# Gated cross-attention and quantised feed-forward: another order in the pipelined step, a last step of its own, and a rearranged seam

## The edit

Nothing of the arithmetic changes. In a step, VectorE does the outer taps of the second tile ahead of `quantise1`. V has three buffers. The absolute sums of the two weights are made by ScalarE in halves over steps 1 to 4, and each weight gets a mean and a scale of its own (w2's in step 4). Steps 14 and 15: step 14 gets 4 matmuls that keep TensorE busy, and step 15 is written out for each engine (`last_step`), with tiles 18 and 19 elsewhere in it, and GpSimd's `round1` behind its scaling. In the seam GpSimd scales tiles 20 and 22 too, ScalarE copies them to `raw` for it, and the order on every engine is another, with more matmuls that keep TensorE busy; `project_down(0)` comes ahead of the last `int_transpose`. In the loop over v, y_transposes 12 to 15 come one turn later (at v = 9 to 11), and so do token scales 12 to 15.

```diff
-OPENED.update({LAST - 4: [LAST, LAST + 1], LAST - 3: [LAST + 2], LAST - 2: [LAST + 3]})
+OPENED.update({LAST - 3: [LAST, LAST + 1], LAST - 2: [LAST + 2], LAST - 1: [LAST + 3]})
...
-        V = [sb(f"V{i}", [P, NH * ROW]) for i in range(2)]
+        V = [sb(f"V{i}", [P, NH * ROW]) for i in range(VB)]
...
-            return T % 2 == 0 and T < FIRST_LATE
+            return T % 2 == 0 and T < FOLDED
 
         def gp_tiles(T):
-            return (min(T, FIRST_LATE) + 1) // 2
+            return (min(T, FOLDED) + 1) // 2
...
             for s in range(NB):
                 if seq(s - 2):
                     norm2(s - 2)
-                    round1(s - 2)
+                    if s < NB - 1:
+                        round1(s - 2)
                 for T in TILES.get(s, ()):
                     if on_gp(T):
                         dequantise(T)
+                if s == NB - 1:
+                    round1(s - 2)
...
             gp.wait_ge(deq_done, 1)
             norm2(NB - 2)
+            dequantise(20)
             quantise2(0)
             round1(NB - 2)
+            dequantise(22)
             norm2(NB - 1)
             quantise2(1)
             round1(NB - 1)
...
-                if s == NB - 1:
-                    y_transpose(0)
+                else:
+                    pe.wait_ge(v_done, NB)
+                    keep_busy(4, ps_k)
+                row_stage(b, 1)
+
+            def last_step():
+                b, a, d = NB - 1, NB - 2, NB - 3
+                T, U_ = TILES[b]
+                project_out(d)
+                hidden(T, LAST)
+                weigh(a)
+                max_transpose(b)
+                int_transpose(d - 1, T)
+                unweighted_transpose(a)
+                row_stage(b, 0)
+                y_transpose(0)
+                hidden(U_, LAST)
+                att_transpose(a)
                 row_stage(b, 1)
 
             def y_transpose(v):
...
@@ -681,21 +710,30 @@
             project_out(NB - 2)
             int_transpose(NB - 3, 20)
             weigh(NB - 1)
-            hidden(20, NB - 2)
+            hidden(20, LAST)
             y_transpose(1)
             unweighted_transpose(NB - 1)
-            hidden(21, NB - 2)
+            y_transpose(2)
+            hidden(21, LAST)
+            pe.wait_ge(x1_done, NB - 1)
+            keep_busy(3, ps_xT)
             att_transpose(NB - 1)
-            y_transpose(2)
+            pe.wait_ge(att_done, NB)
+            keep_busy(2, ps_av)
             project_out(NB - 1)
-            hidden(22, NB - 2)
+            keep_busy(3, ps_av)
+            hidden(22, LAST)
+            y_transpose(3)
             int_transpose(NB - 2, 23)
+            keep_busy(12, ps_av)
+            hidden(23, LAST)
             zq_transpose(0)
-            y_transpose(3)
-            hidden(23, NB - 2)
+            keep_busy(2, ps_av)
+            project_down(0)
             int_transpose(NB - 1, 24)
             for v in range(NB):
-                project_down(v)
+                if v > 0:
+                    project_down(v)
                 if v + 1 < NB:
                     zq_transpose(v + 1)
                 if v in LATE:
...
-                wait(act, av_ready, NG * (n - 1))
-                act.activation(V[n % 2][:, :].rearrange("p (h w) -> p h w", w=ROW)[:, :, 0:DH],
...
                 if seq(a):
                     att_copy(a)
-                if s == NB - 1:
-                    middle_tap(18)
                 if seq(n + 1):
                     k_copy(n + 1)
+
+            def last_step():
+                b, a, d = NB - 1, NB - 2, NB - 3
+                before, now = TILES[b - 1], TILES[b]
+                exponent(a, 1)
+                middle_tap(before[0])
+                raw_copy(now[0])
+                u_copy(a)
+                middle_tap(before[1])
+                int_copy(d - 1)
+                exponent(b, 0)
+                middle_tap(now[0])
+                att_copy(a)
+                exponent(b, 1)
 
...
 
             act.activation(scratch[:, :], ones[:, 0:1], ACT.Silu)
             act.wait_ge(w2q_done, PIECES)
-            act.wait_ge(w1q_done, PIECES)
             u_copy(NB - 1)
+            raw_copy(20)
             silu(0)
+            middle_tap(19)
             int_copy(NB - 3)
+            silu(1)
             middle_tap(20)
             att_copy(NB - 1)
-            silu(1)
+            silu(2)
+            raw_copy(22)
             middle_tap(21)
-            silu(2)
+            int_copy(NB - 2)
+            silu(3)
             middle_tap(22)
-            int_copy(NB - 2)
             quantised_copy(0)
-            silu(3)
+            int_copy(NB - 1)
             middle_tap(23)
-            int_copy(NB - 1)
             for v in range(NB):
...
                 shift_q(b)
+                for T in last[1:2]:
+                    outer_taps(T)
                 if seq(d):
                     quantise1(d)
-                for T in last[1:2]:
-                    outer_taps(T)
                 if seq(a):
                     normalise(a)
-                if d - 1 >= LAST:
-                    remainder(d - 1)
                 if seq(n):
                     row_max(n, 1)
                 for T in tiles[1:2]:
                     dequantise(T)
                 extra(1)
+
+            def last_step():
+                b, a, d = NB - 1, NB - 2, NB - 3
+                before, now = TILES[b - 1], TILES[b]
+                row_max(b, 0)
+                residual1(d)
+                outer_taps(before[0])
+                shift_q(b)
+                outer_taps(before[1])
+                normalise(a)
+                quantise1(d)
+                dequantise(now[1])
+                remainder(d - 1)
+                outer_taps(now[0])
 
             dve.wait_ge(ident_done, 1)
...
 
             residual1(NB - 2)
+            token_scale(0)
+            normalise(NB - 1)
             outer_taps(19)
-            dequantise(20)
-            normalise(NB - 1)
+            quantise1(NB - 2)
+            dequantise(21)
             remainder(NB - 3)
-            token_scale(0)
-            dequantise(21)
-            quantise1(NB - 2)
+            residual1(NB - 1)
             outer_taps(20)
-            residual1(NB - 1)
-            dequantise(22)
             token_scale(1)
+            quantise1(NB - 1)
+            remainder(NB - 2)
             outer_taps(21)
-            remainder(NB - 2)
-            quantise1(NB - 1)
             token_scale(2)
             dequantise(23)
+            outer_taps(22)
             remainder(NB - 1)
-            outer_taps(22)
             for v in range(NB):
-                if v + 3 < NB:
+                if v + 3 < LAST:
                     token_scale(v + 3)
+                if LAST <= v + 2 < NB:
+                    token_scale(v + 2)
                 residual2(v)
-                if v - 1 in LATE or v in LATE:
+                if v <= len(LATE):
                     outer_taps(FIRST_LATE + 3 + v)
```

More of the change, by code:

```diff
@@ L37 @@
 CB = 4
+VB = 3
 PIECES = 4
@@ L184, in build @@
         abs_done, gate_ready, sums_ready, gate_done, mean_done, scale_done, deq_done = (
-            sem("abs_done"), sem("gate_ready"), sem("sums_ready"), sem("gate_done"), sem("mean_done"), sem("scale_done"), sem("deq_done"))
+            [sem(f"abs_done{i}") for i in range(2)], sem("gate_ready"), sem("sums_ready"), sem("gate_done"), sem("mean_done"),
+            sem("scale_done"), sem("deq_done"))
         wq1_step, wq2_step, w1q_done, w2q_done = sem("wq1_step"), sem("wq2_step"), sem("w1q_done"), sem("w2q_done")
@@ L388, in _, with keep_busy @@
         def _(pe):
+            def keep_busy(count, bank):
+                for i in range(count):
+                    pe.matmul(bank[:, 0:P], ident[:, :], ident[:, :], start=True, stop=True)
             def x_transpose(n):
@@ L476, in weigh @@
                         mm = pe.matmul(ps_av[g * ROW:(g + 1) * ROW, j * P:(j + 1) * P],
-                                       V[a % 2][:, h * ROW:(h + 1) * ROW],
+                                       V[a % VB][:, h * ROW:(h + 1) * ROW],
                                        prob[g // PG][:, (g % PG * GH + j) * P:(g % PG * GH + j + 1) * P],
@@ L605, in y_transpose @@
                 mm.then_inc(zT_ready, 1)
-            def keep_busy(count):
-                for i in range(count):
-                    pe.matmul(ps_av[:, 0:P], ident[:, :], ident[:, :], start=True, stop=True)
             pe.wait_ge(ident_done, 1)
-            keep_busy(WARM)
+            keep_busy(WARM, ps_av)
             pe.wait_ge(wk_in, 16)
@@ L615, in _ @@
             x_transpose(0)
-            keep_busy(3)
+            keep_busy(3, ps_av)
             pe.wait_ge(wq_in, 16)
@@ L622, in _ @@
             x_transpose(1)
-            keep_busy(2)
+            keep_busy(2, ps_av)
             pe.wait_ge(wv_in, 16)
@@ L627, in _ @@
             max_transpose(0)
-            pe.wait_ge(v_ones, 2)
+            pe.wait_ge(v_ones, VB)
             project_v(1)
```

(106 more changed lines are left out.)

## The program it belongs to

```
x = x + tanh(g_xattn) * attention(layernorm(x), ctx, ctx)     # 16 sequences of 128 x 256, 16 heads of 16
x = x + tanh(g_ffn) * ffn(layernorm(x))                       # 4 x 512 rows, D = 256, hidden 1024
def act_quant(x):
    scale = 127.0 / clip(max(abs(x), axis=-1), 1e-05)
    return clip(round(x * scale), -128, 127) / scale
def weight_quant(w):
    scale = 1.0 / clip(mean(abs(w)), 1e-05)
    return clip(round(w * scale), -1, 1) / scale
bit_linear(x, w) = einsum(act_quant(x), weight_quant(w))
ffn(x) = bit_linear(silu(depthwise_conv1d(bit_linear(x, w1), taps of 3, bias)), w2)   # conv along each sequence
```

## Baseline

| what | value |
|---|---|
| time, median of 3 runs | 258.53 us (256.13 to 259.03) |
| the profiled execution's own time, and its span | 256.48 us, 253.8 us |
| busy: PE, PEld, DVE, ACT, POOL | 216.5, 175.8, 189.2, 162.6, 124.8 us |
| row maximum L937 of step 14 begins, the next step's begins | 154.23 us, 164.88 us |
| 140 to 150 us: PE, DVE, ACT, POOL busy | 9.46, 8.28, 8.00, 6.50 us |
| 185 to 190 us: PE, DVE, ACT, POOL busy, granted clock | 2.05, 4.76, 2.77, 3.55 us, 1.00 |
| 190 to 195 us: the same | 0.75, 4.86, 1.08, 3.83 us, 0.73 |
| 210 to 220 us: the same | 10.00, 9.72, 7.20, 4.13 us, 1.00 |
| 230 to 240 us: the same | 7.62, 6.29, 3.81, 4.20 us, 0.83 |
| token scale L1088 that opens the loop over v (for v = 3) begins | 202.08 us |

### Profiler output for the unedited kernel

How to read it: one execution, slowest core, us unless ns; L and a number is a source line. 1 busy time by engine, 2 the same in 40 slices (tenths; PEclk the granted TensorE clock), 3 DMA queues, 4 the chain that set the end, 5 groups by cost and what they waited for, 6 DMA issues and landing times.

```text
span 253.8 us, 6484 instructions
## 1 busy us (share of the span) xinstructions
PE 216.5 (85%) x2384; PEld 175.8 (69%) x2396; DVE 189.2 (75%) x383; ACT 162.6 (64%) x318; POOL 124.8 (49%) x229
## 2 busy tenths in 40 slices
PE   7898989989899899998999989797943799995964
PEld 7786777877768677776777768565633588884853
DVE  3354567879779878888878888777599599996741
ACT  2568785567758787877878768464742477763531
POOL 3320353473455767567675675635367223444440
PEclk9999999999999999999999999978696899998899
DMA  6961011011011010100000000000000011101111
GB/s 177 381 211 41 16 32 43 4 44 41 3 41 33 15 43 3 41 3 21 4 4 0 3 4 0 3 0 3 0 0 0 0 46 41 44 24 42 41 42 62
DMA packets 9489, 9.86 MB, mean 39 GB/s; under 512 B 1011, under 2 KB 9203, under 8 KB 9459
## 3 DMA queue, kind: packets, MB, share of 16 engines
q1 hardware_dynamic: 9458, 9.46, 11.6%
HBM read 7.36 MB, written 2.10 MB: 37 GB/s over the span
## 4 chain that ended last, share of the span: by engine, by line
POOL 31%; issue 23%; DVE 22%; PE 19%; ACT 3%; DMA 1%; POOLq 0%; SPq 0%; DVEq 0%; ACTq 0%
POOL rstd L324 5%; DVE zmax L1088 5%; POOL hid L348 4%; POOL xn L334 4%; DVE y L993 3%; PE ps_av L676 3%; DVE y L996 3%; POOL xn L328 3%; POOL xn L316 3%; POOL rstd L308 3%; POOL var L321 3%; DVE qa L973 3%; PE ps_score L603 2%; PE ps_score L452 2%; DVE xres L1098 2%
## 5 line engine op out<-in xcount | busy, mean ns | idle before, releaser
L937 DVE TENSOR_REDUCE smax<-ps_max 128x8 f32<-128x1024 f32 x31 | 37.9, 1223 | 20.5 <-PE ps_max L462 16.9
L749 ACT ACTIVATE prob<-ps_score 128x1024 f32<-128x1024 f32 x32 | 32.7, 1023 | 18.2 <-PE ps_score L452 17.2
L452 PE MATMUL ps_score<-Qs,KT 32*128 32x128 f32 x512 | 37.8, 286 | 3.5 <-ACT QT L744 1.7
L452 PEld LDWEIGHTS ps_score<-Qs,KT 32*128 32x128 f32 x512 | 32.0, 189 | 11.2 <-issue 10.1
L462 PE MATMUL ps_max<-KT,QT 32*128 32x256 f32 x248 | 35.1, 400 | 0.0
L357 POOL TENSOR_SCALAR zq<-y,zmax 128x1024 f16<-128x1024 f32 x16 | 18.3, 1143 | 30.9 <-issue 14.9
L321 POOL TENSOR_SCALAR var<-mv 128x1 f32<-128x1 f32 x16 | 7.9, 496 | 43.2 <-DVE mv L969 43.1
L423 PE MATMUL ps_proj<-xnT,wq 128*128 128x128 f32 x128 | 18.4, 287 | 6.2 <-ACT xnT L723 6.0
L423 PEld LDWEIGHTS ps_proj<-xnT,wq 128*128 128x128 f32 x128 | 15.6, 191 | 9.1 <-ACT xnT L723 8.7
L462 PEld LDWEIGHTS ps_max<-KT,QT 32*128 32x128 f32 x248 | 21.1, 184 | 0.1
L1088 DVE TENSOR_REDUCE zmax<-y 128x1 f32<-128x1024 f32 x16 | 19.4, 1214 | 2.3 <-ACT y L882 2.3
(11 more groups left out here) (138 smaller groups left out, 537.8 us busy)
## 6 DMA issues: line engine op xcount, KB each, us to landing
cin<-ctxT SPq DMA_DIRECT2D x16, 128.0 KB, 2.1
xres<-x SPq DMA_DIRECT2D x16, 128.0 KB, 2.5
out<-xres SPq DMA_DIRECT2D x16, 128.0 KB, 1.7
w1f<-w1T SPq DMA_DIRECT2D x1, 1024.0 KB, 5.6
w2f<-w2T SPq DMA_DIRECT2D x1, 1024.0 KB, 7.9
wk<-wkT SPq DMA_DIRECT2D x1, 256.0 KB, 2.8
wv<-wvT SPq DMA_DIRECT2D x1, 256.0 KB, 3.9
wq<-wqT SPq DMA_DIRECT2D x1, 256.0 KB, 4.2
```

Source lines behind the costliest of these rows:

```text
L452: mm = pe.matmul(ps_score[:, i * 512 + j * P:i * 512 + (j + 1) * P], KT[b % 3][rows, j * P:(j + 1) * P], Qs[rows, j * P:(j + 1) * P], star ...
L749: act.activation(prob[pair][:, :], ps_score[:, :], ACT.Exp, scale=DH ** -0.5).then_inc(exp_done, 1)
L937: dve.tensor_reduce(dst, first_max(n, pair)[:, :].rearrange("p (g t e k) -> p g t e k", g=PG, t=KD, e=2), AX.X, ALU.max).then_inc(max_done, 1)
```

## Forecast, written ahead of the run

VectorE was taken to set the period in steps 7 to 14 and the loop's middle, with idle time in step 15 and the seam. Steps, seam and tail: 258.5 - 4.5 - 4.5 - 3 = 246.5 us, range 241 to 252.5.

## Measured

The kernel now needs 7.1% less time.

The kernel takes 239.34 us (median of 4 runs, 237.32 to 239.47) against 257.33 us for the kernel before, measured beside it; the ratio is 0.9287, 95% interval 0.9211 to 0.9363. The forecast was 246.5 us, with a range down to 241 us: the direction was right, the size too small. Executions of the kernel before lie near 256 us or near 259 us, and the ratios of the last two experiments leave the longer ones out (that of the tail's experiment leaves out two of its own four), so ratios of different experiments compare to no better than about 1%.

The account below looks back on a forecast made before the run.

Parts of the forecast that it names:

- 0.5 to 0.7 us leaves each of steps 7 to 14 when VectorE's second taps fill its wait: Steps 7 to 14: taps ahead of quantise1 fill VectorE's 0.70 us wait, 8 times, about 4.5 us less.
- The loop of TensorE and ScalarE: Steps 7 to 14: these engines' own loop is about 9.9 us, against a step of 10.65 us.
- The third V buffer gives little: In the steps: little gain, since the copy of x waits for the same product anyway.
- The split weight sums: In the steps: spreading the weight sums gives little; no separate size was given.
- Step 15 and the seam: Step 15 up to the loop over v: new orders bring the loop some 6 us earlier, 4.5 us kept.
- GpSimd's scaling of tiles 20 and 22: Seam: VectorE loses two scalings of 0.7 us each, GpSimd gains two of 1.27 us, delaying norm2 and round1.
- The strongest counter-argument of the prediction: Seam waits for GpSimd's chain, steps stay at 10.65 us, time near 261 us; slower by over 1% had chance 0.05.
- One turn leaves the tail, and the transposes become cheaper: Tail of the loop over v: one 2.37 us turn leaves, 1.71 us half-clock transposes become cheaper; about 3 us less.
- the clock in the seam: Step 15 and the seam: TensorE's granted clock noted at 0.52 and 0.59 in parts, with no gain of its own.

Follow-up runs that it names:

- the last two experiments: The kernel after with tiles 20 and 22 scaled by VectorE again, 237.62 us; the kernel after without its 26 filling matmuls, 239.51 us.
- the tail's experiment: The kernel before with y_transposes 12 to 15 and token scales 12 to 15 one turn later, nothing else: 252.51 us against 258.38, ratio 0.9701.

## Review

### Why the prediction had the direction right and the size too small

The main cause of the measured outcome is the pipelined steps. Of the 18.4 us that the profiled span lost, steps 1 to 14 account for 8.9 us, and 8.2 of these come with two edits alone, three buffers of V and VectorE's second taps ahead of quantise1. With the same two edits, and nothing else of the change, 3.6 us also leave step 15 and the seam. Put into the kernel before, the two bring it from 258.38 to 244.26 us, a ratio of 0.9478 (0.9414 to 0.9542), of the 0.9287 that the whole change has. The rest is the tail, 3.9 us by the trace, and some 2.5 us of step 15's and the seam's new order.

**0.5 to 0.7 us leaves each of steps 7 to 14 when VectorE's second taps fill its wait, forecast at -4.5 us: right.** The reasoning was that VectorE waits 0.70 us for GpSimd's normalised rows, and that the second tile's taps can fill it. With the taps moved alone, steps 8 to 12 went from 10.70 to 10.10 us, and the start of step 15 came 4.8 us earlier. The loop of TensorE and ScalarE, read at 9.9 us as the floor, fits too: with both edits the steps took 9.98 us.

**The third V buffer gives little, since the copy of x waits for the same product anyway: wrong, 2.7 us.** The step that failed was a reading of step 14, where the copy of x follows the copy of V at once. From step 13 on there is no sum of x any more, since it is made for sequence s + 3. In steps 1 to 12 ScalarE makes that sum (0.60 us) between the two copies, and all of it stands behind the copy of V, which waited for the product that freed its buffer. The copy of x came 0.5 us later than its transposition allowed, and TensorE's projection waited for it. With the third buffer alone steps 1 to 6 took 2.7 us less, and the later ones nothing, since VectorE's sequence bound those. Once the taps were moved, it set the later steps too: with the taps alone steps 8 to 12 took 10.10 us and steps 13 and 14, without the sum, 9.97 and 9.94; with both edits steps 8 to 13 took 9.98. That is the 0.6 us that the pair has beyond the two gains.

**The split weight sums, forecast at little too: open, at most 0.7 us.** Steps 1 to 6 of the whole change take 56.86 us, against 57.56 with the V buffers and the taps alone. That this is the split is argued from what else differs there, and wasn't isolated.

**Step 15 and the seam, forecast at -4.5 us: 5.7 us by the trace, for another reason than was given.** 37.11 us became 31.02 (and the loop's first turns gave back 0.4). The prediction gave the gain to the new order of step 15 and the seam, and had laid it out: the weighted values of sequence 15 some 4 us earlier counted from the start of step 15, the loop over v 6 us earlier, of which it kept 4.5. They came 4.5 us and 6.1 us earlier. But that the layout comes out is luck in part, since moving the taps alone in the old order already brought 2.9 and 3.6 us of these. Of the 3.6 us, 0.7 is the same wait of VectorE filled in step 15. The rest goes with TensorE's clock: the granted clock of the 20 us from the start of step 15 rose from 0.83 and 0.66 to 1.00, and the 32 matmuls of the weighted values there took 1.08 us instead of 1.94. Only the other 2.5 us came with the written-out last step and the new seam; VectorE's idle time fell from 9.0 to 3.3 us in all. The prediction had seen clocks of 0.52 and 0.59 in the rows, and priced them at nothing.

**GpSimd's scaling of tiles 20 and 22, which the forecast saw as a cost on GpSimd and a saving on VectorE: no gain is shown, and the trace has a cost of 1.1 us.** With VectorE scaling the two tiles again, and all else as after, the kernel took 237.62 us, 0.932 of the kernel before (0.9289 to 0.9352), which the times don't separate from the 0.9287 of the whole change; the profiled step 15 and seam took 29.91 us rather than 31.02. While GpSimd scaled tile 22 (1.75 us), a tap of VectorE beside it took 1.64 us rather than 0.75. The strongest counter-argument of the prediction was that GpSimd's chain becomes what the seam waits for, that the steps stay at 10.65 us, and that the time ends near 261 us. The steps went to 9.98 us, and of the chain VectorE waited 0.27 us for the last block's rows, far too little to turn the result. The Trainium skill, in GPSIMD Engine Reference, section 1 (Specifications), lists GpSimd's interfaces to SBUF as shared with VectorE, with contention where VectorE's instruction has two SBUF inputs. By that entry a tap, which reads `hid` and `y` from SBUF, should suffer beside GpSimd's multiplication, and the trace agrees: 0.75 us alone, 1.64 us beside it.

**One turn leaves the tail, and the transposes become cheaper, forecast at -3 us: right in mechanism, 3.9 us.** With the last four transpositions back and token scales one turn later, and nothing else changed, the stretch from the residual of block 8 to the end took 19.44 us, against 23.39. One turn is 2.37 us. The remaining 1.5 us is the clock: the two transpositions and project_down behind the last taps took 1.18, 1.91 and 1.83 us, the last two at half clock, and take 1.04 to 1.09 us now. TensorE had waited 3.17 us for the last taps just before; now it waits 1.73 us and then has project_down(9). The term allowed only 0.6 us beyond the turn for this. The Trainium skill, in TensorE: Matmul & The Clock Gate, section "What's actually happening", names 1.2 and 2.4 GHz as the two states; by that, as an estimate, the same eight matmuls should take about twice as long in the lower one, and 1.04 against 1.91 us agrees.

The sum missed by 7.2 us: 4.4 in the steps (8.9 instead of 4.5, of which 2.7 are the V buffer's, the rest the split sums' 0.7, the pair's 0.6 and the first rounding down), 1.2 in the seam, 0.9 in the tail. The rest, 0.7 us, lies in the base: the sum began at 258.5 us, and the kernel before took 257.33 us when measured beside the kernel after (the medians fell by 18.0 us, the spans by 18.4). The range of 241 to 252.5 us was centred on terms that erred to the same side: two were set at nothing or little (the clock in the seam, the V buffer), and the seam's had been cut from 6 us to 4.5.

### What to carry to other kernels

Read the period of a software pipeline in a middle step, and check what the last steps leave out: here a sum of 0.6 us that was absent from the step read hid a buffer's worth of 0.45 us a step. Filling a wait of the engine that binds a step can pay twice where TensorE's clock is low in the stretch behind it (here 0.7 us of the wait and 2.9 us more in step 15 and the seam), so look for both prices, the idle time and the longer matmuls. Before an engine is relieved by giving elementwise work on SBUF to GpSimd, look at what the relieved engine does in the meantime: its own instruction may be lengthened by more than the work that was taken from it.

### What the runs showed of the hardware that was not expected

- A VectorE tap of 128x508 with two SBUF inputs took 0.75 us alone and 1.64 us beside a GpSimd multiplication of 128x512, which itself took 1.75 us there and 1.27 or 1.28 us in ten of its other eleven places in the same kernel. The tap just before, begun 0.09 us ahead of the multiplication, took 0.71 us as elsewhere; the long tap, begun within it, ended 0.55 us after it. The one that began later was held each time. The kernel without the filling matmuls shows the same, 1.63 and 1.74 us.
- TensorE's clock changed where no instruction of TensorE had: with VectorE's taps moved, in the steps alone, it was 1.00 for the 20 us from step 15 on (0.83 and 0.66 before).
- It also differed between executions of the same instructions. The tail with its old order took 23.26 to 24.69 us in four traces, with the first transpositions behind the last taps at 1.18 us (partly at full clock) or 1.97 us; the loop's first turn took 3.37 or 4.9 us.
- In the kernel without the filling matmuls the loop's first turn took 5.86 us at a clock of 0.53, where the kernel after took 3.79 at 1.00.
